# Scores of 16 heads in one step over four PSUM banks, with finer steps and a new order of all queues

### Which function is being tuned?

```python
# attention a, for each chunk of 128 tokens (S is the running state)
scores = einsum('bhtd,bhsd,hts->bhts', qi, ki, mask)   # mask: causal decay of each head
intra = einsum('bhts,bhsd->bhtd', scores, vi)
cross = einsum('bhtd,ht,bhde->bhte', qi, lam_t, S)
o = scale * (intra + cross)                            # then two rms norms and a ternary projection
# ffn
probs = softmax(x @ router_w + router_b); top 2, renormalized -> gates
expert_out = gelu(einsum('bsh,ehd->ebsd', x, expert_w) + expert_b)
y = einsum('bse,ebsd->bsd', gates, expert_out) @ out_w + out_b
# attention b, linear and causal
q = (q @ fq1_w.T + fq1_b) * (q @ fq2_w.T + fq2_b)      # k in the same way
o = rmsnorm_per_head(causal_linear_attention(q, k, v)) @ wo.T
```

### Which lines change?

- `scores(u)` writes all 16 heads in one step, over the two banks of EX and the two of S, with the four row groups in turn. It waits for both masks of the unit before and for all gelus of the experts two units back (`experts_before`); the first expert group of a unit waits until the first mask of unit u + 2 has read EX (`scores_before`).
- `mask(u, 0)` reads EX and `mask(u, 1)` reads S, both after the one score step. The folded weights of the second attention go through the banks TA and TF, now one tile TT.
- All `fill`, `keep_array` and `keep_clock` products are dropped; the 28 `warm_up` products stay, now all at the head of TensorE's queue, ahead of `sum_magnitudes(0)`.
- ScalarE's table loads are placed by hand: the table for exp first, for gelu ahead of the first tanh, for the square root ahead of `squares_b`, for gelu again behind `roots_b`. `tanh(8)` stands ahead of `gelu(8, 0)`.
- VectorE's long steps are cut into single instructions (`choose` into seven, `combine` into eight, the statistics into three, `features` into two) with semaphores of their own, and the norm factors of the heads take one reciprocal ahead of the root and three steps behind it, where five stood.
- The queues of all four engines are in a new order. The loads and what is computed are the same.

```diff
@@ -92,8 +90,8 @@
 
 
         S = psum("S", [P, 2 * 512])
-        TA = psum("TA", [P, 512])
-        TF = psum("TF", [P, 512])
+        TT = psum("TT", [P, 2, 512])
+        TA, TF = TT[:, 0, :], TT[:, 1, :]
         EX = psum("EX", [P, 2, 512])
...
@@ -285,6 +285,18 @@
         def pair_of(u):
 
             return u if u <= OWN_U else u + 1
+
+        def score_bank(j):
+
+            return EX[:, j, :] if j < 2 else S[:, 512 * (j - 2):512 * (j - 2) + 512]
+
+        def experts_before(u):
+
+            return NT if u == LAST else max(u - 2, 0)
+
+        def scores_before(u):
+
+            return LAST if u == LAST else min(u + 2, NT - 1)
 
         def values_of(u):
 
...
@@ -637,7 +656,7 @@
 
             def folded_hi(k):
                 act.wait_ge(s_fold, k + 1)
-                act.activation(wb_hi[:, k, 0:4 * D], EX[:].rearrange("p g n -> p (g n)"), ACT.Copy).then_inc(s_bhi, 1)
+                act.activation(wb_hi[:, k, 0:4 * D], TT[:].rearrange("p g n -> p (g n)"), ACT.Copy).then_inc(s_bhi, 1)
 
             def mixture_hi():
...
-            gelu_table()
+            exp_table()
             token_decays()
             hi_h(0)
             decays(0)
-            decays(1)
             evac_qkv(0)
             hi_h(1)
+            decays(1)
...
             hi_h(5)
-            evac_qT(4)
             evac_kT(4)
             squares_o(1)
-            expert_hi(0, 2)
+            hi_x(0)
+            hi_z(1)
+            evac_qkv(5)
+            gelu_table()
             tanh(0)
-            evac_qkv(5)
-            hi_z(1)
-            expert_hi(1, 3)
...
-            hi_x(3)
-            gelu(2, 3)
-            root_table()
+            copy_values(0)
             tanh(3)
...
+            hi_b(6)
             gelu(7, 3)
-            hi_b(6)
             hi_a(7)
             copy_values(6)
             hi_b(7)
             copy_values(7)
+            root_table()
             squares_b()
             roots_b()
+            gelu_table()
             hi_z(8)
             hi_x(8)
+            tanh(8)
             gelu(8, 0)
-            tanh(8)
             gelu(8, 1)
             gelu(8, 2)
             gelu(8, 3)
...
@@ -830,7 +850,7 @@
 
             def fill(n):
                 for _ in range(n):
-                    pe.matmul(TF[:, D:D + P], ones[:], ones[:], start=True, stop=True)
+                    pe.matmul(GB[:, D:D + P], ones[:], ones[:], start=True, stop=True)
 
             def keep_array(n):
                 for _ in range(n):
@@ -855,15 +875,12 @@
 
                 if k == 0:
                     pe.wait_ge(ld_fold, 16 * 3)
-                    pe.wait_ge(p_state, 2)
-                    pe.wait_ge(p_qT, 2)
-                    pe.wait_ge(p_kT, 2)
+                    pe.wait_ge(s_mean, 2)
                 else:
-                    pe.wait_ge(s_bhi, k)
                     pe.wait_ge(s_blo, k)
                 for i in range(8):
                     m, f = i // KH, i % KH
-                    last = pe.matmul(EX[:, m // 2, D * (m % 2) + P * f:D * (m % 2) + P * f + P],
+                    last = pe.matmul(TT[:, m // 2, D * (m % 2) + P * f:D * (m % 2) + P * f + P],
                                      (wq_n, wk_n, wq_n, wk_n)[m][:, f, P * k:P * k + P], bd[:, m, :], start=True,
                                      stop=True)
                 last.then_inc(s_fold, 1)
...
@@ -908,27 +925,28 @@
                                      dense(n, f), start=True, stop=True)
                 last.then_inc(p_kv, 1)
 
-            def scores(u, half):
+            def scores(u):
 
                 n = ORDER[u] if u < LAST else None
 
-                since(pe, a_p, 2 * u + half)
-                if u == 0 and half == 0:
+                if n is None:
+                    pe.wait_ge(b_kT, 1)
+                    pe.wait_ge(b_qT, 1)
+                else:
+                    since(pe, p_qT, n + 1)
+                    since(pe, p_kT, n + 1)
+                if u == 0:
                     pe.wait_ge(p_state, 3)
                     pe.wait_ge(p_qT, 3)
                     pe.wait_ge(p_kT, 3)
-                if n is None:
-                    pe.wait_ge(b_qT, 1)
-                    pe.wait_ge(b_kT, 1)
-                else:
-                    since(pe, p_qT, n + 1)
-                    since(pe, p_kT, n + 1)
-                for m in range(8):
-                    i, j = m // 2, m % 2
-                    r = slice(ROWS * (2 * half + j), ROWS * (2 * half + j) + ROWS)
-                    k_r, q_r = (kT_b[r, i % 2, i // 2, :], qT_b[r, i // 2, :]) if n is None else (
-                        kT[r, n, i % 2, i // 2, :], qT[r, n, i // 2, :])
-                    last = pe.matmul(S[:, 512 * j + P * i:512 * j + P * i + P], k_r, q_r, start=True, stop=True)
+                since(pe, a_p, 2 * u)
+                since(pe, f_gelu, GROUPS * experts_before(u))
+                for i in range(4):
+                    for j in range(4):
+                        r = slice(ROWS * j, ROWS * j + ROWS)
+                        k_r, q_r = (kT_b[r, i % 2, i // 2, :], qT_b[r, i // 2, :]) if n is None else (
+                            kT[r, n, i % 2, i // 2, :], qT[r, n, i // 2, :])
+                        last = pe.matmul(score_bank(j)[:, P * i:P * i + P], k_r, q_r, start=True, stop=True)
                 last.then_inc(a_sc, 1)
 
...
@@ -947,6 +965,7 @@
                 since(pe, a_p, 2 * u + 2)
                 if u == 0:
                     pe.wait_ge(p_v, 1)
+                    pe.wait_ge(s_blo, 2)
                 for f in range(KH):
...
@@ -1021,12 +1041,13 @@
                 last.then_inc(f_lg, 1)
 
             def experts(u, g):
-                since(pe, f_hi, u + 1)
                 since(pe, f_lo, u + 1)
                 since(pe, f_gelu, GROUPS * u + g - 1)
+                if g == 0:
+                    pe.wait_ge(a_p, 2 * scores_before(u) + 1)
+                    pe.wait_ge(f_hi, u + 1)
                 if u == 0:
 
-                    pe.wait_ge(s_blo, 2)
                     pe.wait_ge(s_elo0, g + 1)
...
@@ -1125,214 +1147,194 @@
                                      skip_group_check=True)
                 last.then_inc(b_inter, 1)
 
-            sum_magnitudes(0)
             warm_up(4)
             warm_up(6)
+            warm_up(18)
+            sum_magnitudes(0)
+            turn_h(0)
             sum_magnitudes(1)
-            turn_h(0)
-            warm_up(18)
+            project(0)
             turn_h(1)
-            project(0)
-            fill(6)
             turn_h(2)
+            turn_qk(0)
+            state_products(0)
             project(1)
-            state_products(0)
-            turn_qk(0)
+            project(2)
             turn_h(3)
-            project(2)
+            turn_qk(1)
+            turn_qk(2)
             state_products(1)
-            turn_qk(1)
-            fill(4)
-            turn_qk(2)
+            state_products(2)
+            project(3)
+            turn_qk(3)
             fold(0)
-            state_products(2)
-            scores(0, 0)
+            state_products(3)
+            scores(0)
+            turn_h(4)
             fold(1)
-            scores(0, 1)
-            fill(16)
+            project(4)
+            scores(1)
             heads(0)
-            project(3)
+            state_products(4)
+            project_out(0)
             sums(0)
-            project_out(0)
-            turn_qk(3)
-            state_products(3)
-            scores(1, 0)
-            turn_h(4)
-            project(4)
-            scores(1, 1)
+            turn_qk(4)
+            scores(2)
+            turn_h(5)
+            inter(1)
+            heads(1)
             turn_x(0)
-            inter(1)
-            state_products(4)
-            heads(1)
-            turn_h(5)
-            turn_qk(4)
-            scores(2, 0)
+            project(5)
             router(0)
...
-            turn_b(7)
-            scores(8, 1)
             project_k(7)
             values_b(7)
-            keep_array(4)
+            heads_own(1)
             state_b(7)
-            heads_own(1)
             inter_b()
-            keep_clock(3)
-            keep_clock(8)
             turn_z()
             project_out(8)
-            keep_clock(9)
             turn_x(8)
             router(8)
             experts(8, 0)
             experts(8, 1)
             experts(8, 2)
             experts(8, 3)
-            keep_clock(5)
-            keep_clock(2)
             turn_a(8)
             mix_out(8)
-            keep_clock(1)
 
         @block.vector
         def _(dve):
...
@@ -1406,17 +1410,18 @@
                 last.then_inc(p_state, 1)
 
             def mask(u, half):
-                since(dve, a_sc, 2 * u + 1 + half)
+                since(dve, a_sc, u + 1)
                 since(dve, a_o, u)
                 heads = slice(8 * half, 8 * half + 8)
                 if u == 0:
                     dve.wait_ge((s_decay0, s_decay1)[half], 1)
```

(292 more changed lines are left out.)

624 lines of the change are left out of this document (342 added, 282 removed).

### Where does the old version spend its time?

The page is one execution under the profiler, slowest core; times in us unless marked ns, Lnnn a source line. Parts: engine busy times, 40 slices in busy tenths (PEclk is TensorE's granted clock), DMA queues, the critical chain, the costliest instruction groups (busy, mean ns, idle before and its releaser), DMA issues.

```text
span 216.5 us, 4483 instructions; the slowest of 8 cores (212.3 to 216.5 us)
## 1 busy us (share of the span) xinstructions
PE 193.3 (89%) x1616; PEld 169.1 (78%) x1616; DVE 156.7 (72%) x437; ACT 89.0 (41%) x208; POOL 60.6 (28%) x89
## 2 busy tenths in 40 slices
PE   0788989979988999999989999999998979996893
PEld 0788878868876878888878798888987959895782
DVE  4598569364999787996788799889798586424382
ACT  2366683553466662343951332315324141130340
POOL 1013582584544505207003233042040142101000
PEclk9999999995999999999999999999999999998899
DMA  5999940000000000000000000000000000000000
GB/s 147 269 302 316 295 149 3 0 3 0 0 2 3 0 5 0 3 0 0 3 2 0 5 0 3 0 0 3 2 0 0 3 0 0 3 0 3 0 2 24
DMA packets 3957, 8.38 MB, mean 39 GB/s; under 512 B 480, under 2 KB 1760, under 8 KB 3680
## 3 DMA queue, kind: packets, MB, share of 16 engines
q1 hardware_dynamic: 3936, 8.10, 12.3%
HBM read 7.96 MB, written 0.13 MB: 37 GB/s over the span
## 4 chain that ended last, share of the span: by engine, by line
PE 64%; DVE 15%; issue 9%; ACT 5%; DMA 3%; POOL 2%; SPq 1%; DVEq 0%; POOLq 0%; ACTq 0%
PE EX L1034 15%; PE S L931 7%; PE KB L1073 6%; PE TA L953 4%; DMA wproj_f<-in_wproj 3%; PE TF L1052 3%; PE GB L891 2%; PE TF L833 2%; DVE wout_f L1517 2%; PE TA L995 2%; PE EX L866 2%; PE S L829 2%; PE TA L942 2%; PE GB L1117 2%; PE S L842 2%
## 5 line engine op out<-in xcount | busy, mean ns | idle before, releaser
L1517 DVE SCALAR_TENSOR_TENSOR wout_f<-hb,gates,wout_f 128x256 f32<-128x256 f32 x63 | 31.4, 498 | 2.8 <-ACT hb L620 0.6
L620 ACT ACTIVATE hb<-EX 128x512 f32<-128x512 f32 x36 | 21.4, 598 | 28.8 <-PE EX L1034 28.7
L1034 PE MATMUL EX<-we_hi,x_hi 128*128 128x512 f32 x72 | 30.0, 416 | 0.0
L1034 PE MATMUL EX<-we_hi,x_lo 128*128 128x512 f32 x72 | 28.5, 395 | 0.0
L1034 PE MATMUL EX<-we_lo,x_hi 128*128 128x512 f32 x72 | 28.4, 395 | 0.0
L1415 DVE TENSOR_TENSOR pr<-S,decay 128x1024 f32<-128x1024 f32 x16 | 19.5, 1216 | 2.4 <-PE S L931 2.4
L369 POOL TENSOR_TENSOR r2m<-u,mhalf 128x1 f32<-128x1 f32 x8 | 4.4, 556 | 58.1 <-DVE u L1422 58.1
L931 PE MATMUL S<-qT,kT 32*128 32x128 f32 x256 | 19.5, 292 | 0.7 <-DVE state_a L1403 0.7
L931 PEld LDWEIGHTS S<-qT,kT 32*128 32x128 f32 x256 | 16.3, 194 | 3.4 <-issue 1.6
L1073 PE MATMUL KB<-wb_hi,h_hi 128*128 128x256 f32 x50 | 14.8, 296 | 1.6 <-DVE h_lo L1551 1.6
L1034 PEld LDWEIGHTS EX<-we_hi,x_lo 128*128 128x128 f32 x72 | 13.5, 188 | 3.2
(11 more groups left out here) (241 smaller groups left out, 497.4 us busy)
## 6 DMA issues: line engine op xcount, KB each, us to landing
we_f<-in_wexp SPq DMA_DIRECT2D x2, 1024.0 KB, 14.5
xs<-in_x SPq DMA_DIRECT2D x1, 896.0 KB, 9.8
wqkv_f<-in_wqkv SPq DMA_DIRECT2D x2, 384.0 KB, 4.6
rw<-in_rows SPq DMA_DIRECT2D x1, 644.0 KB, 14.2
sbd<-in_wlast SPq DMA_DIRECT2D x2, 256.0 KB, 8.5
kT<-in_wlast SPq DMA_DIRECT2D x2, 256.0 KB, 10.0
c<-in_cst SPq DMA_DIRECT2D x1, 330.5 KB, 7.1
wproj_f<-in_wproj SPq DMA_DIRECT2D x1, 256.0 KB, 7.3
```

What stands on the lines that cost most here:

```text
L620: act.activation(hb[:, g, :], EX[:, g % 2, :], ACT.Gelu_apprx_tanh).then_inc(f_gelu, 1)
L1034: last = pe.matmul(EX[:, g % 2, :], h[:, P * k:P * k + P], w[:, k, group(g)], start=(k == 0 and i == 0), stop=(k == KH - 1 and i == 2))
L1517: dve.scalar_tensor_tensor(out=acc[:, e % 2, :], in0=h, scalar=gates[:, e:e + 1], in1=acc[:, (e + 1) % 2, :], op0=ALU.mult, op1=ALU.add).t ...
```

### What were the times without the change?

| | value |
|---|---|
| measured times | 220.68, 221.12, 219.51 us |
| profiled execution | 218.42 us, span of the slowest core (core 7) 216.5 us |
| spans of the cores | 212.3 to 216.5 us |
| mean granted TensorE clock of a core | 0.974 (core 7), 0.990 to 1.000 (the others) |
| TensorE (PE) busy | 193.3 us, 89% |
| VectorE (DVE) busy | 156.7 us, 72% |
| ScalarE (ACT) busy | 89.0 us, 41% |
| GpSimd (POOL) busy | 60.6 us, 28% |
| chain that ended last | PE 64%, DVE 15%, issue 9%, ACT 5%, DMA 3% |

### What was predicted before the run?

It took TensorE to bound the kernel through its middle, with VectorE next, and summed 6.5 + 2.5 + 1.3 + 0.4 + 1 = 11.7 us off 220.7 us to 209 us, with 201 to 217 us for 8 in 10.

### Faster or slower?

Change in run time: -6.4%.

The kernel after takes 204.98 us (median of 10, 203.85 to 206.77) against 219.68 us before. The ratio is 0.9362 with a 95% interval of 0.9311 to 0.9413, which is 14.0 us less (the two medians lie 14.7 us apart). Some executions are in a slower state, in which cores of one die show a lower granted clock, and the ratios leave these out.

The account below looks back on a forecast made before the run.

Parts of the forecast that it names:

- the largest single term: Score step with all 16 heads over four row groups: 6.5 us credited of 10 us over nine units.
- the last unit: Last unit: table load off the path, two steps dropped, ones left out; 1.3 + 0.4 + 1 us forecast saved.
- The score step: Each unit's scores: 16 heads in about 1.05 us instead of 2.18 us; 10 us over nine, 6.5 credited.
- the discount: Score saving credited at 6.5 of 10 us: EX held 1.22 us for each first mask, VectorE with 15% slack.
- The strongest way to the other side: Eight units: shared banks make TensorE stand through both masks, 19.5 us, ending at 225 us; slower by over 1%: 0.08.
- The ones ahead of the first heads step: At the start: 3.77 us of ones mostly outlast the 1.22 us mask they cover; dropping them saves 2.5 us.
- The warm-up ahead of the weight sums: At the start: warm-up products moved ahead of the weight sums, counted as zero.
- its three terms: Last unit: table load 1.28 us off the path, two dropped steps 0.4 us, ones overrunning the layer norm about 1 us.
- the bad case: TensorE standing through both masks in eight units, ending at 225 us; a lower last-unit clock would add to it.
- The table load: Last unit: the 1.28 us table load leaves the path, counted as 1.3 us saved.
- two dropped steps: Last unit: two of five steps behind the root go, at 0.18 us and a gap each, 0.4 us saved.
- The 1 us by which nine ones overran the layer norm: Last unit: 3.64 us of ones overrun the layer norm they cover; dropping them saves about 1 us.

### Why was the prediction right, and where it was not?

The forecast was 209 us with a range of 201 to 217 us; measured were 205.0 us, 14.0 us less than before where 11.7 us were forecast. The direction and the largest single term were right. Two misses of some 6 us each, to opposite sides, hid each other: the new order, which had no term, gained about 6 us, and the last unit, which was to get 2.7 us shorter, got 3.3 us longer. That the total came so close is luck in this part.

**The main cause.** TensorE bounded the kernel, and the change took 18.5 us of its work away ahead of the last unit without making it wait longer: on core 1, whose span is near the median of the cores, busy time up to that point fell from 175.0 to 156.6 us and idle time went from 15.5 to 17.0 us. Of that work 9.6 us is the score step, and most of the rest is the 34 filling products (the old kernel without them and with the table loads moved has 7.7 us less of it by the median of the cores, 9.5 us on core 1). Two things share most of the result. The first is the shorter score step: with two row groups at a time and a few extra products, 4.9 and 10.6 us more of work in nine steps cost 3.6 and 7.7 us, so the real difference is worth about 7.0 us. The second is the new order of the queues with the finer steps, which kept the removed work from turning into waits: the old order with the fillers out and the new one with the score step stretched to its old length have nearly equal TensorE work (165.6 and 164.5 us), and the old one idled 21.9 us, the new one 14.5 us, a difference of 7.4 us. Neither of the two is the gain alone.

**The score step (right).** The prediction read 32 ns for each record of the heads products in four groups and 68 ns for the scores in two, and put 16 heads at 1.05 us instead of 2.18. They take 1.11 us. It credited 6.5 us of 10 because EX, the experts' pair of banks, is held for the mask and because VectorE has little slack; the runs give about 7.0 us of 9.6. The size was right; the reason it gave for the discount was not tested, and TensorE was not seen standing for the mask (next paragraph). The Trainium skill says, in "TensorE: Matmul & The Clock Gate", section "Part 3: Packing small matmuls — row/col tiling", that a weight load overlaps with matmuls in flight only when its row group differs. The trace agrees as far as it goes: in the step of four groups, weight loads of 0.19 us run beside products of other groups of 0.28 us. How much four groups gain over two is told by the runs: with all four groups in turn a step takes 1.11 us, with the same products in pairs of groups 1.65 us.

**TensorE standing through the masks (did not happen).** The strongest way to the other side was 19.5 us of TensorE standing in eight units. Between the first expert product and that of unit 7, TensorE is idle for 2.05 of 92.54 us after, against 2.24 of 100.54 us before. Other work stands between a score step and the experts that need EX: on core 1, the step at 90.87 us is followed by the router's products and by key products of the second attention. VectorE did come close to its limit, as the slack suggested: 84.67 of 92.54 us in that stretch, 91%, where it was 85%.

**The ones ahead of the first heads step (size plausible, mechanism in part).** 2.5 us were forecast for leaving out 16 ones, 3.77 us less one mask of 1.22 us. No run leaves out these 16 alone. With all 34 filling products left out of the old kernel, it ran 3.2 us faster (1.1 to 5.2). In the place of the 16 ones TensorE then waited 1.68 us for the mask, and other waits came later: up to the last unit its median busy time fell by 7.1 us and its median idle time rose by 5.8 us.

**The warm-up ahead of the weight sums (about right).** It was counted as zero. On core 1 the first score product starts at 33.89 us after and at 33.37 us before, with one more tile projected ahead of it. The granted clock of this stretch was 0.90 there, and 1.00 before; no run shows what of that is due to the place of the warm-up, or what it cost.

**The order and the finer steps (missed).** The prediction gave them no term. The failing step: it took TensorE as busy throughout, so that removed work shortens the time, and did not ask what idle time the removed products leave behind in the old order, which the new order then avoids. Without fills and with the new table loads, the old kernel gains only 3.6 us (ratio 0.9836) and idles 21.9 us up to the last unit. What is left of the 14.0 us after the score step (7.0), these small parts (3.6) and the loss in the last unit (2.8, what putting its ones back gained) is 14.0 - 7.0 - 3.6 + 2.8 = 6.2 us, known to some 3 us to either side and near the 7.4 us of idle time. Of these 7.4 us, 5.4 lie ahead of the first expert product, in the first 55 to 60 us. No run has the old order with the new score step or the new order with coarse steps, so how the 6 to 7 us divide between the queues, between order and finer steps, and how much needs the four banks of the one score step, stays open.

**The last unit (wrong in sign).** 2.7 us were to be gained there; it became 3.3 us longer, 24.16 to 27.43 us on core 1 (the medians of the cores are 24.7 and 27.6 us). The sum left out the clock, and its three terms came out differently.

- The clock. The prediction mentioned a lower clock only as an aggravation of the bad case. Without the products of ones the granted clock of this stretch fell from 1.00 to 0.68 on core 1, and from 0.91 to 1.00 down to 0.62 to 0.68 over the cores, part of it spent at the lower level, 1.2 GHz; the engine had only short groups of products between waits for the norms and the layer norm. With the 28 products of ones put back the clock was 0.92, the 24 expert products took 5.74 us instead of 7.86, and the whole kernel took 202.9 us, 2.8 us less. The Trainium skill says in "TensorE: Matmul & The Clock Gate", section "Part 1: The HAM clock gate", that the throttled clock is the default and activity releases it; the two traces agree, 0.68 without the ones and 0.92 with them.
- The table load was sized at 1.3 us and two dropped steps at 0.4 us. From the end of the squares to the scaled heads it took 194.78 - 191.67 = 3.11 us before and 176.79 - 174.73 = 2.06 us after, 1.05 us less. The load of before ran beside VectorE's sum of the squares, which was ready at 192.16 + 0.17 = 192.33 us, so the root at 192.98 us waited only some 0.6 us for it; the dropped steps gave their 0.4 us. The rows of before and then of after show it:

```profile
191.69 1.28 ACT L528 ACT_TABLE_LOAD   x1
191.70 0.42 DVE L1610 TENSOR_REDUCE u<-wqkv_f 128x16 f32<-128x256 f32 x1 [2.23 <-ACT wqkv_f L532]
192.16 0.17 DVE L1612 TENSOR_SCALAR u<-u 128x16 f32<-128x16 f32 x1
...
192.98 0.22 ACT L528 ACTIVATE root<-u 128x16 f32<-128x16 f32 x1
...
194.36 0.42 DVE L1629 TENSOR_TENSOR wqkv_f<-TA,r 128x256 f32<-128x256 f32 x1
```

```profile
174.76 0.42 DVE L1643 TENSOR_REDUCE u<-wqkv_f 128x16 f32<-128x256 f32 x1 [1.22 <-ACT wqkv_f L551]
...
176.37 0.42 DVE L1663 TENSOR_TENSOR wqkv_f<-TT,r 128x256 f32<-128x256 f32 x1
```

- The 1 us by which nine ones overran the layer norm was read on the slowest core, and it is right there: the layer norm is ready at 200.65 + 0.41 = 201.06 us and the turn that needs it starts at 201.97 us, 0.9 us later. But these ones ran at a low clock. On core 1, at the full clock, the same nine take 2.17 us, end at 199.25 us, and the layer norm is ready only at 199.41 + 0.41 = 199.82 us, so nothing was to gain there. The rows of the slowest core, before:

```profile
198.33 3.80 PE L842 MATMUL S<-ones 128*128 128x128 f32 x18
...
200.65 0.41 DVE L1475 TENSOR_SCALAR wq_n<-wqkv_f,mv_f,rs_f 128x255 f32<-128x255 f32 x1 [0.73 <-POOL rs_f L373]
201.97 0.38 PE L1007 MATMUL TF<-c,wq_n 128*128 128x128 f32 x2
```

### What carries over to other kernels?

Products that fill TensorE's queue are worth little to remove where the order around them would only wait instead (here 7.1 us of work out, 5.8 us of idle time in): compare the busy and the idle time of a stretch, and ask what the idle time becomes without them. Small products in row groups gained when all four groups took turns within one step, and some 0.73 of each microsecond passed into the time, in the new order; what it would bring in the old one was not measured. Before dropping ones in a last stretch of short dependent groups, price what follows at both clock levels; here they paid for themselves although they held up a transpose by 0.9 us. Fewer of them ahead of that transpose might pay more; this was not tried.

### What did the runs show of the hardware that was not expected?

Two halves of a score step written back to back cost less than two halves apart: 1.65 us in pairs of row groups within one step, 2 x 1.09 us as two steps with other products between. In the trace of the pairs the second pair's products start 0.6 us before the first pair's end.

VectorE's last step of the layer norm, the same instruction on 128x255 elements, took 0.73 us after and 0.41 us before in the last unit. After, GpSimd's addition of the bias runs beside it:

```profile
182.21 0.72 POOL L393 TENSOR_TENSOR wproj_f<-wqkv_f,rw 128x256 f32<-128x256 f32 x1
182.35 0.73 DVE L1486 TENSOR_SCALAR wq_n<-wqkv_f,mv_f,rs_f 128x255 f32<-128x255 f32 x1 [0.74 <-POOL rs_f L385]
```

Before, that addition had run from 197.88 to 198.60 us and was over by the time (core 1 in both):

```profile
199.41 0.41 DVE L1475 TENSOR_SCALAR wq_n<-wqkv_f,mv_f,rs_f 128x255 f32<-128x255 f32 x1 [0.74 <-POOL rs_f L373]
```

Over all nine units its mean rose from 453 to 591 ns. The Trainium skill says in "SBUF — State Buffer", section "SBUF: two separate sides", that VectorE (in the modes that use two ports, or with two inputs in SBUF) and GpSimd share one pair of ports as an exclusive lock, so that whoever comes second waits for the whole instruction. The slower row fits in direction, not in size: GpSimd's addition ends at 182.93 us, VectorE's step 0.15 us later, where a full wait and then 0.41 us would end 0.41 us later. No run took GpSimd's step away, so the cause is not shown.
